# Two small transfers per window are begun by ScalarE instead of SyncE, in a windowed-attention block

### Which function is being tuned?

```
def _lepe_attn(q, k, v, cw, cbias, H_sp, W_sp):
    ...
    qw = to_win(q) * scale
    kw = to_win(k)
    ...
    attn = jax.nn.softmax(jnp.einsum('whnd,whmd->whnm', qw, kw), axis=-1)
    o = jnp.einsum('whnm,whmd->whnd', attn, vw) + lepe
```

### Which lines change?

The block that waits for the stored maxima and issues the two transfers leaves SyncE's program. It goes, unchanged but for the engine, into ScalarE's, behind the exponential `u == 4`; the activation that writes `mxb` comes one exponential earlier, behind `u == 3`.

```diff
 (SyncE, slot)
-                        if j == 0 and t.R:
-                            if t.R.w == 0 and t.R.branch == 0:
-                                sp.wait_ge(s_kset, 2 * (b + 1))
-                            sp.wait_ge(s_mxe, t.nR + 2)
-                            settle(sp)
-                            for odd in range(2):
-                                at = rows_of(odd)[1]
-                                sp.dma_start(cat_heads(0, odd)[at:at + 2, t.R.q, :],
-                                             mxb[U * odd:U * odd + U, :]).then_inc(s_mrow, DMA)
 (ScalarE)
+                def fill_max_rows(t):
+                    if t.R.w == 0 and t.R.branch == 0:
+                        act.wait_ge(s_kset, 2 * (b + 1))
+                    act.wait_ge(s_mxe, t.nR + 2)
+                    settle(act)
+                    for odd in range(2):
+                        at = rows_of(odd)[1]
+                        act.dma_start(cat_heads(0, odd)[at:at + 2, t.R.q, :],
+                                      mxb[U * odd:U * odd + U, :]).then_inc(s_mrow, DMA)
+
                 def slot(t):
                     for u in range(U):
                         if t.T:
                             exponentials(t, u)
+                        if u == 4 and t.R:
+                            fill_max_rows(t)
```

### Where does the old version spend its time?

The page is one execution under the profiler, slowest core; times in us unless marked ns, Lnnn a source line. Parts: engine busy times, 40 slices in busy tenths (PEclk is TensorE's granted clock), DMA queues, the critical chain, the costliest instruction groups (busy, mean ns, idle before and its releaser), DMA issues. The chain is left out here.

```text
span 6274.3 us, 106957 instructions
## 1 busy us (share of the span) xinstructions
PE 5612.9 (89%) x28078; PEld 1977.1 (32%) x28078; DVE 4342.1 (69%) x9217; ACT 3853.0 (61%) x8341; POOL 3750.5 (60%) x6810
## 2 busy tenths in 40 slices
PE   0699999897899999996999998969999989888888
PEld 0322222344222222443222223442222224334443
DVE  4577788554777887445778885547778865477776
ACT  6677777535577777336777774356777763355554
POOL 4677777313777776126777773147777751166666
PEclk9899999999899999998999999989999999899998
DMA  8111111111111111111111111111111111111111
GB/s 224 39 39 39 39 39 39 39 47 37 38 39 39 39 39 31 51 44 36 39 39 39 39 39 40 45 35 41 39 39 39 39 40 43 44 44 41 44 44 31
DMA packets 386492, 278.80 MB, mean 44 GB/s; under 512 B 88721, under 2 KB 352721, under 8 KB 386001
## 3 DMA queue, kind: packets, MB, share of 16 engines
q1 hardware_dynamic: 386000, 273.13, 18.6%
HBM read 86.17 MB, written 50.33 MB: 22 GB/s over the span
## 5 line engine op out<-in xcount | busy, mean ns | idle before, releaser
L984 DVE TENSOR_REDUCE mx<-ps 128x2 f32<-128x1024 f32 x2048 | 2413.4, 1221 | 738.8 <-PE ps L560 730.3
L828 ACT ACTIVATE work<-ps 128x512 f32<-128x512 f32 x4096 | 2227.8, 599 | 721.9 <-PE ps L572 687.7
L572 PE MATMUL ps<-work 98*128 98x512 f16 (+1 forms) x4096 | 1346.9, 385 | 32.4 <-ACT work L828 7.9
L1279 POOL TENSOR_TENSOR cv_acc<-cv_acc,cv_tmp 128x192 f32<-128x192 f32 (+1 forms) x1792 | 1126.5, 629 | 0.0
L582 PE MATMUL ps<-work,vaug 128*20 128x512 f32 x8192 | 1080.5, 599 | 36.5 <-ACT work L828 3.8
L1273 POOL TENSOR_SCALAR cv_tmp<-vT,cw 128x192 f32<-128x192 f32 (+1 forms) x2048 | 893.2, 439 | 319.7 <-POOL cv_acc L1279 319.7
L870 ACT ACTIVATE work<-ps,cols 128x512 f32<-128x512 f32 x512 | 351.8, 687 | 758.8 <-PE ps L678 755.3
L1189 POOL TENSOR_TENSOR lnr<-mv,konst 128x4 f32<-128x4 f32 (+1 forms) x320 | 64.0, 200 | 1135.5 <-DVE mv L952 1107.0
L560 PE MATMUL ps<-work 64*128 64x512 f16 x4096 | 633.3, 388 | 117.1 <-DMA work<-parts 80.2
L572 PEld LDWEIGHTS ps<-work 98*128 98x128 f16 (+1 forms) x4096 | 335.3, 97 | 1183.2 <-ACT work L828 736.1
L738 PE MATMUL ps<-work,att 128*128 128x512 f32 x1024 | 523.1, 653 | 22.9 <-DVE imgT L1154 22.9
(11 more groups left out here) (127 smaller groups left out, 6938.7 us busy)
## 6 DMA issues: line engine op xcount, KB each, us to landing
work<-parts SPq DMA_DIRECT2D x4096, 32.0 KB, 2.0
work<-in_x SPq DMA_DIRECT2D x32, 512.0 KB, 5.5
xn_scratch<-work SPq DMA_DIRECT2D x32, 512.0 KB, 4.3
work<-xn_scratch SPq DMA_DIRECT2D x128, 128.0 KB, 2.6
imgT<-xn_scratch SPq DMA_DIRECT2D x128, 128.0 KB, 2.8
imgT<-in_x SPq DMA_DIRECT2D x128, 128.0 KB, 2.7
x_scratch<-imgT SPq DMA_DIRECT2D x128, 128.0 KB, 2.3
att<-x_scratch SPq DMA_DIRECT2D x32, 512.0 KB, 4.5
```

The costliest lines, as they stand in the source:

```text
L572: pe.matmul(ST[u % 2], kcat[0:depth_of(j), t.T.q, head(j), P * i:P * i + P], qcat[0:depth_of(j), t.T.q, head(j), :], start=True, stop=True ...
L828: act.activation(probs[:, u % 8, :], ST[u % 2], ACT.Exp).then_inc(s_exp, 1)
L984: dve.tensor_reduce(mx[:, t.M.q % 2, :, 0, 2 * g + p], SM[p], AX.X, ALU.max, negate=True) \
L1279: pool.tensor_tensor(acc[cut], acc[cut], tmp[(n - 1) % 2][cut], ALU.add).then_inc(s_cvc, 1)
```

### What were the times without the change?

| what | value |
|---|---|
| median of three runs | 6289.29 us |
| profiled execution, its own time | 6276.12 us |
| its span | 6274.3 us |
| mean granted clock of TensorE | 0.963 |
| TensorE (PE) busy | 5612.9 us (89%) |
| VectorE (DVE) busy | 4342.1 us (69%) |
| ScalarE (ACT) busy | 3853.0 us (61%), of it exponentials 2227.8 us (x4096) |
| GpSimd (POOL) busy | 3750.5 us (60%) |
| DMA, queue of SyncE (q1) | 386000 packets, 18.6% of 16 engines |

### Faster or slower?

Run time went up by 1.2%.

The changed kernel takes 6355.57 us (median of 4 runs, 6353.55 to 6368.04) against 6282.74 us of the kernel before, measured again beside it: a ratio of 1.0117, with a 95% interval of 1.0101 to 1.0134. It is slower by 73 us. The profiled execution took 6355.82 us, its span is 6354.0 us, the mean granted clock is 0.963 as before.

The account below looks back on a forecast made before the run. It took TensorE, busy 196.3 of 200 us, to bound the attention stage: 0.45 us x 256 slots is 115 us on 6285 us, shifted a little up for issues hindering one another, giving 6415 us, between 6275 and 6600 us.

Parts of the forecast that it names:

- TensorE bounds the attention stage: Attention stage, 256 slots of 14.2 us: TensorE, busy 196.3 of 200 us, has no slack to win a delay back.
- nothing is gained on SyncE: SyncE loses two issues, 1.37 us, but this ends no wait; nobody waits for the q and k copies behind them.
- the issues hold ScalarE as they hold SyncE: Two issues hold ScalarE's sequencer; the next exponential starts 1.1 to 1.2 us later and ends near 809.9 us.
- The delay that reaches TensorE: After ScalarE's idle 0.71 us before the copy, scores and sums come about 0.45 us later a slot, 115 us in all.
- the sum: Issue delay on ScalarE less its idle 0.71 us before the copy: about 0.45 us a slot, x 256 is 115 us.
- issues of ScalarE and SyncE that hinder one another: SyncE begins four copies just when ScalarE would issue; possibly some tenths of a microsecond a slot more, shifting the estimate slightly up.
- The way to no slowdown: Both issues hide under the exponential in flight and ScalarE's idle 0.71 us; time stays 6285 us; within 0.3% had chance 0.22.

### Why was the prediction right, and where its size was off?

The main cause of the measured 73 us: what stands behind the issue of a transfer in an engine's program starts only when the issue is done, here 0.62 to 0.65 us for each, and the two stand in front of an exponential that TensorE waits for. With the two issues merely added behind exponential 4, and SyncE left as it was, the kernel took 6364.31 us; with the two behind exponential 9 instead, 6286.75 us, against 6280.04 us.

- That TensorE bounds the attention stage and has little slack to win a delay back held. It was busy 196.3 of 200 us there before, and three issues in a row cost some 178 us more than two, where the full length of the third in each of 256 slots is 166 us.
- That nothing is gained on SyncE held. With the transfers off its queue and ScalarE's issues in idle time, the ratio to the kernel before was 1.0001. In the stretch from 700 to 1100 us no engine waited for SyncE's copies, before or after; TensorE's waits for them (80.2 us before, 79.8 us after) were four, once in each image.
- That the issues hold ScalarE as they hold SyncE held. The exponential behind them was expected to end near 809.9 us of the slot looked at; it ended at 2.33 us after the start of the `mxb` activation, which is 809.82 us there.
- The delay that reaches TensorE was forecast as 0.45 us a slot, 115 us in all. This term was too large: it was 0.28 us in one branch and 0.33 us in the other. In the second branch (14.20 to 14.48 us a slot) the missing 0.17 us can be followed. The exponential ended some 0.06 us sooner than the sum had it, as the two issues took 1.31 us and not the 1.37 us that they take on SyncE. And the copy of v started 0.11 us before the exponential's end (805.86 against 805.97 us), since ScalarE overlaps the end of one instruction with the start of the next, while the sum had set the two end to end. With a threshold in the way, an error of 0.17 us in a delay of 1.1 us took away more than a third of what was forecast to reach TensorE. The path was also incomplete: the sum sent the delay through the copy of v and the exponentials behind it, and left out that the scores two places behind the late exponential wait for it directly, as they reuse its PSUM bank. TensorE idled 0.17 us there in both branches and its next work came 0.33 us late; in the first of the two branches that is the slot's whole loss (14.09 to 14.42 us); in the second 0.05 us of it is won back before the sums with v.
- The forecast added a little for issues of ScalarE and SyncE that hinder one another. That was wrong for ScalarE. SyncE issued its copies of q and k from 804.27 us on, beside ScalarE's two, and ScalarE's took 0.635 us each (median) all the same, less than SyncE takes for the same two. The forecast of 6415 us was 59 us above the measured time: 42 us are the excess of the sum (115 against 73 us), 11 us this addition, and 7 us the kernel before, which took 6289 us in the first runs and 6283 us beside the changed one.
- The way to no slowdown, that the issues hide under the exponential in flight and the idle 0.71 us, is real, but for one issue and not for two: with one transfer on ScalarE and one on SyncE the kernel took 6283.08 us.

SyncE's own issues were hardly slowed either. One of its issues took 1.67 us beside ScalarE's two, but such issues are no sign of ScalarE: of SyncE's 4096 issues of q and k copies, 99 took over 1.27 us before the change (the longest 1.96 us) and 113 after it (the longest 2.04 us), and the sixteen of a slot took 9.98 us together before and 10.09 us after. Whether ScalarE's issues cause the 0.1 us is not shown.

### What carries over to other kernels?

Cost an issue of a transfer on a compute engine as an instruction of that engine (here 0.65 us, longer than an exponential of 128 x 512), although the profile's busy share leaves it out, and look for the idle time right behind it in the same stream: what fits is free, and what exceeds it is lost, nearly in full, if the engine behind has no slack. Look also for the engine that waits for the late instruction directly. The same two issues cost 73 us behind exponential 4 and nothing behind exponential 9, where ScalarE waited 1.08 us anyway. When a delay meets a threshold, take the overlap of neighbouring instructions from the timeline before subtracting, as a small error of the delay is a large error of the rest.

### What did the runs show of the hardware?

- A transfer of 4 KB took 0.62 to 0.65 us to issue on ScalarE behind exponential 4 (median 0.635 us), against 0.66 to 0.68 us on SyncE.
- ScalarE's stream runs ahead of its arithmetic. In the kernel with the issues behind exponential 9, the first issue began at 811.60 us, 0.03 us before exponential 9 itself (811.63 us), although it stands behind it in the program; behind exponential 4 it began 0.20 us after that one's start, once the `mxb` activation that it waits for had ended. So an activation that has already been handed over runs alongside an issue, and only what stands behind the issue is held.
- The profile books an engine's idle time behind its own issue under two names, "issue" (0.99 us with two) and the last releaser that it knows (1.61 us "<-PE" with three). Neither is a wait for another engine here.
